# Four graph layers on one core: two edge sorts, the edge projection and the first norm and tables joined in one phase

### Which function is being tuned?

```python
edge_index = jnp.stack([src, dst])
h = jnp.maximum(_layernorm(x, axis=-1), 0.0)
x = x + _L0_gnn_ref(h, edge_index, edge_attr_18, L0_gnn_Wqkv, ...)      # qkv = h @ Wqkv + bqkv; softmax and sum by src
h = jnp.maximum(_layernorm(x, axis=-1), 0.0)
x = x + _L1_gnn_ref(h, edge_attr_64, edge_weight, edge_index, ...)      # keys: k[src] + (edge_attr_64 @ We + be); by dst
h = jnp.maximum(_layernorm(x, axis=-1), 0.0)
x = x + _L2_gnn_ref(h, L2_gnn_weight, ..., src, dst, edge_type_8)       # sum by dst of (h @ weight[rel])[src]
h = jnp.maximum(_layernorm(x, axis=-1), 0.0)
x = x + _L3_gnn_ref(h, src, dst, L3_gnn_W, ...)                         # softmax and sum by dst
```

### Which lines change?

`sort_edges`, `edge_projection` and `load_x` are replaced by one phase, `sort_all`. The src keys are counted alone, as before. Beside each step of the src scatter the engines now also project one step of edge features (without the bias, which is added to the key bias of the second layer's tables instead) and count one step of dst keys, into another half of the bank of the running table. Beside the dst scatter, once in four steps, one block of nodes is normalized and multiplied with the first layer's weights. x is loaded beside the keys, all four edge arrays are loaded once, and the segment heads of both orders are read at the end. The comparison that builds the one-hot rows of positions reads its row of numbers from PSUM (float32) instead of SBUF (bfloat16), and so does the one of the relation sums (float32 before and after). The transposed digits use one PSUM bank instead of two.

```diff
-def sort_edges(nc, C, O, label, key_dram, other_dram, attr_dram, type_dram, weight_dram, blank):
-
-    A, W = O.attrs, O.width
...
+def sort_all(nc, C, A, x, by_src, by_dst, projected, kv0, q0):
+
+
     ps = C.psum
...
+            @block.vector
+            def _(dve):
+                dve.memset(x[96:P], 0.0).then_inc(x_cleared, 1)
...
+                dve.tensor_copy(ps[:, IOTA, 0:P], C.iota[:])
...
+        def position_ones(dve, K, hi_out, lo_out, cols, ready):
+
+            dve.tensor_tensor(hi_out, ps[:, IOTA, 0:NB].unsqueeze(1).to_broadcast([P, G, NB]),
+                              bc(K.hi_b[:, cols], NB), ALU.is_equal).then_inc(ready, 1)
+            dve.tensor_tensor(lo_out, ps[:, IOTA, 0:P].unsqueeze(1).to_broadcast([P, G, P]),
+                              bc(K.lo_b[:, cols], P), ALU.is_equal).then_inc(ready, 1)
...
+        def scatter(K, attr_dram, words, beside):
+
+
+            O, A_, rec = K.order, K.order.attrs, K.rec
...
+                            beside.scalar(act, j, b, d, tail)
+                        act.wait_ge(scattered[u], turn_of(j, b) * P)
...
+                        dve.tensor_tensor(pos_i[:, u, :], base[:, u, :], rank[:, u, :], ALU.add).then_inc(pos_ready, 1)
+                        beside.vector(dve, j, b, tail)
...
+                        for d in range(PAIRS):
+                            pe.wait_ge(table_ready, n(PAIRS, d + 1))
+                            beside.tensor_table(pe, j, b, d, tail)
+                            for c in (2 * d, 2 * d + 1):
+                                last = pe.matmul(ps[0:NB, TABLE, 0:P], hot_hi[:, u, c, :], hot_lo[:, u, c, :],
+                                                 start=False, stop=False, skip_group_check=True)
+                            last.then_inc(table_moved, 1)
+                            for c in (2 * d, 2 * d + 1):
+                                pe.wait_ge(row_used[c % 2], n(4, c // 2))
+                                pe.matmul(ps[:, 2 + c % 2, 0:P], hot_hi_t[:, u, c, :], table[:, d % 2, :],
+                                          start=True, stop=True).then_inc(looked_up, 1)
+                            if ahead and d in (1, 2):
+                                turn(*ahead, d - 1)
+                            if ahead and d in (2, 3):
+                                keys(*ahead, d - 2)
+                            beside.tensor(pe, j, b, d, tail)
...
+        class FirstPass:
...
+            def vector(dve, j, b, tail):
+                u = b % 2
+                if not opening(j, b, 2):
+                    dve.wait_ge(next_used, at(j, b)(1, 0) - 1)
+                position_ones(dve, keys_of[1], next_hi[:, u], next_lo[:, u], bass.ds(at(j, b)(G, 0), G), next_ready)
...
+            def count(pe, u, tiles):
+                for c in tiles:
+                    last = pe.matmul(ps[0:NB, TABLE, P:2 * P], next_hi[:, u, c, :], next_lo[:, u, c, :],
+                                     start=False, stop=False, skip_group_check=True)
+                return last
...
+            def tensor_table(cls, pe, j, b, d, tail):
+                if opening(j, b, 1):
+                    return
+                if d == 0:
+                    pe.wait_ge(next_ready, at(j, b)(2, 0))
+                last = cls.count(pe, (b + 1) % 2, (2 * d, 2 * d + 1))
+                if d == PAIRS - 1:
+                    last.then_inc(next_used, 1)
...
+            def turn(pe, j, b, h, tail):
...
+                for i in range(2):
+                    c = 4 * h + 2 * i
+                    last = pe.transpose(ps[:, SPARE, P * i:P * i + P], feat[:, u, c:c + 2, :].rearrange("p c a -> p (c a)"), C.ident[:])
...
+            def multiply(pe):
+                for i in range(2):
+                    last = pe.matmul(ps[:, SPARE, 2 * P + 2 * H * i:2 * P + 2 * H * i + 2 * H], feat_t[:, i, :], duo_w[:], start=True, stop=True)
+                return last
...
+            def tensor(cls, pe, j, b, d, tail):
+                n = at(j, b)
+                if d == 0:
+                    if not opening(j, b, 1):
+                        pe.wait_ge(feat_taken, n(2, 0))
+                        cls.multiply(pe)
+                    cls.turn(pe, j, b, 0, tail).then_inc(feat_made, 1)
+                if d == 2:
+                    pe.wait_ge(feat_taken, n(2, 1))
+                    cls.multiply(pe)
+                    cls.turn(pe, j, b, 1, tail).then_inc(feat_made, 1)
...
+            def scalar(cls, act, j, b, d, tail):
+                n, u = at(j, b), b % 2
+                if d == 1:
+                    act.wait_ge(feat_made, n(2, 1))
+                    if not opening(j, b, 1):
+                        cls.take_products(act, 1 - u, 1)
+                    cls.take_turned(act).then_inc(feat_taken, 1)
...
+                if d == 3:
+                    act.wait_ge(feat_made, n(2, 2))
+                    act.wait_ge(feat_stored[u], turn_of(j, b) * 16)
+                    cls.take_products(act, u, 0)
+                    cls.take_turned(act).then_inc(feat_taken, 1)
...
+        scatter(keys_of[0], A["edge_attr_18"], [("seg", keys_of[0].seg, False), ("lo", keys_of[0].lo_b, False), ("idx", dst_i, True)], FirstPass)
...
+                lay_out(dve, by_dst, ps[0:NB, TABLE, P:2 * P], 1)
...
+        class SecondPass:
...
+            def vector(dve, j, b, tail):
+                if tail:
+                    return
+                if b == 0:
+                    block_x = x[:, bass.ds(j, 1), :].rearrange("p o w -> p (o w)")
+                    dve.bn_stats(out=stats[:], in_=block_x).then_inc(moments_ready, 1)
+                    dve.wait_ge(moments_ready, j * 3 + 1)
+                    dve.sem_inc(moments_begun, 1)
+                    dve.bn_aggr(out=moments[:], in_=stats[:]).then_inc(moments_ready, 1)
+                    dve.wait_ge(moments_ready, j * 3 + 2)
+                    dve.tensor_scalar(root[:, 0:1], moments[:, 1:2], LN_EPS, None, ALU.add).then_inc(moments_ready, 1)
+                if b == 1:
+                    dve.wait_ge(root_done, j + 1)
+                    dve.reciprocal(root[:, 2:3], root[:, 1:2]).then_inc(shift_ready, 1)
+                    dve.wait_ge(shift_ready, j * 2 + 1)
+                    dve.scalar_tensor_tensor(out=shift[:], in0=moments[:, 0:1], scalar=-1.0, in1=root[:, 2:3],
+                                             op0=ALU.mult, op1=ALU.mult).then_inc(shift_ready, 1)
+                if b == 3:
+                    dve.wait_ge(qkv_done, j + 1)
+                    dve.wait_ge(kv_stored, j * 16)
+                    dve.scalar_tensor_tensor(out=q0[:, bass.ds(j, 1), :].rearrange("p o w -> p (o w)"), in0=ps[:, SPARE, 0:QW], scalar=QSCALE,
+                                             in1=qkv_b[:, 0:QW], op0=ALU.mult, op1=ALU.add).then_inc(qkv_staged, 1)
+                    dve.tensor_tensor(kv_row[:], ps[:, SPARE, QW:QW + KV], qkv_b[:, QW:QW + KV], ALU.add).then_inc(qkv_staged, 1)
...
+            def tensor(pe, j, b, d, tail):
+                if tail or b != 2:
+                    return
+                if d == 0:
+                    pe.wait_ge(cur_ready, j + 1)
+                    pe.wait_ge(qkv_staged, j * 2)
+                    for k in range(2):
+                        last = pe.transpose(ps[:, SPARE, P * k:P * k + P], cur[:, P * k:P * k + P], C.ident[:])
+                    last.then_inc(cur_turned, 1)
+                if d == 2:
+                    pe.wait_ge(cur_copied, j + 1)
+                    for k in range(2):
+                        last = pe.matmul(ps[:, SPARE, 0:QW + KV], cur_t[:, k, :], qkv_w[:, k, :], start=(k == 0), stop=(k == 1))
+                    last.then_inc(qkv_done, 1)
...
+            def scalar(act, j, b, d, tail):
+                if tail:
+                    return
+                if b == 0 and d == 3:
+                    act.wait_ge(moments_ready, j * 3 + 3)
+                    act.activation(root[:, 1:2], root[:, 0:1], ACT.Sqrt).then_inc(root_done, 1)
+                if b == 1 and d == 3:
+                    act.wait_ge(shift_ready, j * 2 + 2)
+                    act.activation(cur[:], x[:, bass.ds(j, 1), :].rearrange("p o w -> p (o w)"), ACT.Relu,
+                                   bias=shift[:], scale=root[:, 2:3]).then_inc(cur_ready, 1)
+                if b == 2 and d == 1:
+                    act.wait_ge(cur_turned, j + 1)
+                    act.copy(cur_t[:], ps[:, SPARE, 0:2 * P].rearrange("p (k e) -> p k e", k=2)).then_inc(cur_copied, 1)
...
+        scatter(keys_of[1], projected, [("seg", keys_of[1].seg, False), ("lo", keys_of[1].lo_b, False), ("idx", src_i, True),
+                                        ("rel", rel_i, True), ("weight", weight, False)], SecondPass)
...
-                dve.memset(acc[:], 0.0).then_inc(cleared, 1)
+                dve.tensor_copy(ps[:, 7, 0:P], C.iota[:]).then_inc(cleared, 1)
+                dve.wait_ge(cleared, 1)
...
```

(144 more changed lines are left out.)

686 lines of the change are left out of this document (342 added, 344 removed).

### Where does the old version spend its time?

How to read it: one execution, slowest core, us unless ns; L and a number is a source line. 1 busy time by engine, 2 the same in 40 slices (tenths; PEclk the granted TensorE clock), 3 DMA queues, 4 the chain that set the end, 5 groups by cost and what they waited for, 6 DMA issues and landing times. The chain is left out here.

```text
span 9415.9 us, 145453 instructions
## 1 busy us (share of the span) xinstructions
PE 6793.6 (72%) x33108; PEld 4843.0 (51%) x33109; DVE 5377.0 (57%) x15215; ACT 3541.4 (38%) x10620; POOL 5521.9 (59%) x5197
## 2 busy tenths in 40 slices
PE   5888876888857989994777777568655554677774
PEld 3656665655544666662455555455334342444453
DVE  7655536655545777776799999621122223445445
ACT  0222221222224766671466666223100001567662
POOL 0777751677754767660577777100477771677771
PEclk9999996555559999997999999779877775677777
DMA  3111132111114555551566666201334441344442
GB/s 137 16 16 16 16 97 88 25 27 27 27 25 113 139 136 139 136 130 45 149 175 174 174 171 177 71 10 61 116 101 104 103 104 32 88 100 102 100 100 41
DMA packets 1008534, 849.80 MB, mean 90 GB/s; under 512 B 756062, under 2 KB 833195, under 8 KB 1004425
## 3 DMA queue, kind: packets, MB, share of 16 engines
q0 software_dynamic: 262032, 658.85, 25.5%
q1 hardware_dynamic: 715421, 155.45, 8.3%
q10 hardware_dynamic: 30634, 30.87, 0.9%
HBM read 724.10 MB, written 120.67 MB: 90 GB/s over the span
## 5 line engine op out<-in xcount | busy, mean ns | idle before, releaser
L885 POOL DMA_INDIRECT edges_kv<-kv,edges_rec x1712 | 1992.8, 1164 | 1007.6 <-issue 510.9
L995 PE MATMUL banks<-edges_kv,edges_hot 128*128 128x288 f32 (+2 forms) x5136 | 1611.5, 465 | 676.2 <-DVE edges_kv L1233 474.4
L995 PEld LDWEIGHTS banks<-edges_kv,edges_hot 128*128 128x128 f32 x5136 | 1081.9, 221 | 1072.6 <-issue 541.1
L1388 POOL DMA_INDIRECT edges_rows<-rel,edges_rec x856 | 865.9, 1012 | 986.3 <-DMA edges_rec<-by_dst_records 738.9
L885 POOL DMA_INDIRECT edges_kv<-feat,edges_rec x856 | 919.0, 1074 | 484.2 <-issue 255.6
L380 POOL DMA_INDIRECT by_src_records<-sort_src_rec,sort_src_pos_i x808 | 831.7, 1029 | 448.1 <-issue 434.4
L380 POOL DMA_INDIRECT by_dst_records<-sort_dst_rec,sort_dst_pos_i x808 | 836.1, 1035 | 440.0 <-issue 422.7
L1404 PE MATMUL banks<-edges_rows,edges_hot 128*128 128x256 f32 x1712 | 654.3, 549 | 493.4 <-DMA edges_rows<-rel,edges_rec 480.2
L1225 DVE TENSOR_TENSOR acc<-edges_pair_sums,acc 128x288 f32 (+2 forms) x1284 | 559.8, 436 | 586.8 <-DMA edges_kv<-feat,edges_rec 435.6
L1404 PEld LDWEIGHTS banks<-edges_rows,edges_hot 128*128 128x128 f32 x1712 | 449.9, 275 | 697.8 <-issue 439.3
L1093 ACT ACTIVATE edges_off<-columns,edges_column 128x128 bf16<-128x128 f32 x2568 | 784.8, 390 | 1.2 <-issue 1.2
(11 more groups left out here) (382 smaller groups left out, 13324.5 us busy)
## 6 DMA issues: line engine op xcount, KB each, us to landing
edges_kv<-kv,edges_rec POOLq DMA_INDIRECT x1712
edge_proj_feat<-in_edge_attr_dram SPq DMA_DIRECT2D x100, 256.0 KB
rel<-tables_stage SPq DMA_DIRECT2D x25, 1008.0 KB
by_dst_records<-by_dst_blank ACTq DMA_DIRECT2D x1, 17120.0 KB, 78.3
edges_rec<-by_dst_records SPq DMA_DIRECT2D x107, 160.0 KB
edges_rows<-rel,edges_rec POOLq DMA_INDIRECT x856
edges_kv<-feat,edges_rec POOLq DMA_INDIRECT x856
by_src_records<-sort_src_rec,sort_src_pos_i POOLq DMA_INDIRECT x808, 2.1
```

The source lines that it names most:

```text
L885: pool.indirect_dma_start(kv[:, r, c, 0:koff + DIM], None, tab, bass.IndirectOffsetOnAxis(ap=reci[:, r, c, idx:idx + 1], axis=0)).then_inc ...
L995: last = pe.matmul(ps[:, 6 + m % 2, 0:OW], hot[:, b % 2, c, :], kv[:, b % BUFS, c, koff:koff + OW], start=(c % 2 == 0), stop=(c % 2 == 1))
L1388: pool.indirect_dma_start(rows[:, b, c, :], None, tab, bass.IndirectOffsetOnAxis(ap=reci[:, b, c, idx:idx + 1], axis=0)).then_inc(gathered ...
```

### How fast was the old version?

| what | us |
|---|---|
| measured time, median of 3 (9410.97 to 9416.98) | 9415.97 |
| profiled execution, its own time | 9417.96 |
| its span | 9415.9 |
| 1332 to 1490 us (projection): busy PE / DVE / ACT / POOL | 140.16 / 42.89 / 59.10 / 55.73 |
| 1514 to 1657 us (counting dst): busy PE / DVE | 103.56 / 142.75 |
| 300 to 1200 us (src scatter): busy PE / DVE / ACT / POOL | 748.24 / 523.85 / 233.36 / 688.23 |
| 2787 to 2910 us (first norm and tables): busy PE / DVE / ACT / POOL | 55.52 / 38.11 / 23.20 / 0.95 |

### What was expected?

GpSimd was taken to set the pace where the change acts, about 10.7 us a scatter step. The sum was 9416 - 332 - 111 - 55 - 55 + 80 = 8943, say 8945 us, range 8850 to 9060.

### Faster or slower?

Change in run time: -3.0%.

The kernel takes 9139.59 us after the change (median of 8 runs, 9131.03 to 9143.43) against 9417.7 us before; the ratio is 0.9699, with a 95% interval of 0.9688 to 0.9709. That is 278 us less, where 471 us less were forecast.

A forecast was written before the change was run, and what follows sets the result against it.

The forecast's parts named there:

- The stages that went: Between src and dst scatter 332 of 350 us go; at first norm and tables 111 of 127; second segment-head reading costs 10.
- The iota in PSUM: Comparison reading its iota from PSUM stretches no scatter: 55 us off the dst scatter, another 55 us off the relation gathers.
- The src step: Src scatter step with projection and counting added: 11.5 us expected instead of about 10.7, GpSimd then waiting, plus 80 us.
- The strongest way to the other side: Chains of both scatter passes become the limit at 13.3 us a step, about 9440 us in all; chance of slower 0.03.
- The size of TensorE's part: Work added to TensorE in each src scatter step: about 2.7 us, from the table's durations.
- The start: Before the first src scatter: loading x beside the keys gives 10 us.

The follow-up runs named there:

- run 72: Not a run number: 72 counts issues over 1.1 us in the kernel after the change with the iota back in SBUF; that kernel took 9254.91 us.

### Why the forecast of 8945 us was wrong, and the direction right

The change makes the kernel 278 us faster because the work of two stretches without scatters now runs beside the scatters: 364 us between the last src and the first dst scatter (edge projection, loads, counting of dst keys) became 28 us, and 146 us between the last dst scatter and the first layer's first gather (norm and tables) became 34 us. Together that is 448 us. Two stages that GpSimd paces, the dst scatter and the relation gathers, became 58 and 57 us shorter. Against this the src scatter, which took in the projection and the counting, grew by 289 us, from 1087 to 1375 us. The forecast had allowed 80 us for that growth, from 10.7 to 11.5 us a step, and this one term is the miss: with 289 in its place the sum is 8945 + 209 = 9154 us, within 15 us of what was measured.

**The stages that went: right.** The forecast took off 332 us between the scatters, and 336 went; 111 us at the first norm and tables less 10 us for reading the segment heads, and 111.5 went.

**The iota in PSUM: right, and shown by itself for the relation gathers and for most of the dst scatter.** The forecast was 55 us each for the dst scatter and the relation gathers, because the comparison with both inputs in SBUF stretched one issue in eight from 0.96 to 1.81 us; the stages lost 58 and 57 us, and no dst scatter took more than 0.973 us. With only the iota put back in SBUF the long issues returned (up to 1.96 us in the dst scatter), the dst scatter took 36 us longer and the relation gathers 59 us. The other 22 us of the dst scatter did not come back: in that run 72 issues were longer than 1.1 us, against 99 in the kernel before, and all together took 814.0 us instead of 836.1 (773.5 with the iota in PSUM). The Trainium skill, "SBUF — State Buffer", section "SBUF: two separate sides", says that VectorE and GpSimd share a pair of ports as an exclusive lock, which a VectorE operation with two SBUF inputs holds against a GpSimd operation that reads SBUF. The stretched issues agree with it, and so does their absence when one input lies in PSUM.

**The src step: wrong.** The forecast set it at 11.5 us: a chain of 8.9 us before, and of the added 1.6 us of VectorE, 2.7 us of TensorE and 1.2 us of ScalarE only a part on it. The step took 13.6 us (1375.4 us for 101 steps), because TensorE had become the limit, and it also stood still for a while in every step. It works in program order, and the added pieces stand between its table lookups, for which VectorE waits. From 300 to 1500 us it was busy, by the profile, for 1077.3 us of 1200 and waited 122.5 us for the one-hot rows of the dst keys, which VectorE builds only when the positions of a step are done. So a step is 12.2 us of TensorE's work, against 8.9 us before the change (748.24 of 900 us busy), and 1.4 us of a wait that the forecast put at nothing.

Taking pieces away shows the same sum. With the projection in a phase of its own the step fell by 2.4 to 11.2 us, 9.7 us of work and the same 1.4 us of waiting. With the counting in a loop of its own it fell by 1.3 to 12.3 us: the wait for the one-hot rows went, with 0.6 us of work, but 0.7 us of waiting for the projection's features came. With the second half of the projection moved into the wait, behind the last lookups, and the feature load issued ahead of the record load, the same work took 12.4 us a step, 12.3 of them busy, and the kernel 9031 us, 0.9571 of the time before on the same chip, against 0.9699 for the change as it was made. The move without the reordered load gave only 13.2 us a step, since in every other step TensorE then waited, mostly about 1.1 us and at times 3 us, for features that stood behind a load waiting for older scatters. The strongest way to the other side that the forecast named, steps of 13.3 us in both passes, came true in the src pass alone; the dst scatter took 10.2 us a step.

**The size of TensorE's part: too low.** Of the 2.7 us, 1.7 us were projection, from the separate phase, where its twelve matmul records a step took 172.6 us of TensorE in 101 steps. (This counts records that overlap twice; the busy rows of the kernel before, 140.16 and 103.56 us, give 2.4 us for both additions.) Beside the scatter the same records took 348.0 us, 3.4 us a step, because a record of the product took 428 ns instead of 278. In a phase by itself, slowed by an addition on VectorE in each step, the record took 422 ns at a granted clock of 0.50, the 1.2 GHz level; in the same phase without the additions it took 273 ns at 0.99, the 2.4 GHz level. So the records beside the scatter are as long as those at the lower level. A busy time taken at the upper level did not hold there. Of TensorE's busy time the projection took 2.5 us a step (12.2 less 9.7).

**The start: a small miss.** Loading x beside the keys was to give 10 us; the first scatter came 1.8 us earlier. VectorE had the keys ready at 34.4 us, but the barrier held it until 57.6 us, while SyncE was still issuing loads of x and of weights.

So joining all phases was not all gain. With the projection in a phase of its own and the rest as changed, the kernel took 0.9596 of the time before, against 0.9699: the projection costs 246 us beside the scatter and 154 us alone. The counting came out near even, 133 us beside it and 143 us alone.

What stays open: why fewer issues of the dst scatter were long when the iota was put back; why TensorE had the lower clock level beside the scatter and in the slowed phase, where the profile has it busy nearly all the time; and shifts of -20 and +13 us in the later stages, whose code changed only by the bias that is added to the second layer's keys. The stretch from the first layer's gathers to the relation gathers took between 3752 and 3776 us in the profiles of the kernels with the change.

### What carries over to other kernels?

Work that is put beside a paced loop is free only where its engine waits: look at each engine's program order, and put the piece where the engine stands idle, not between a producer and the instruction that another engine is waiting for. Add up what that engine is busy for in a step and what it waits for there, and price the piece at the clock level of the stretch that it moves into, not at that of a dense phase. See which loads queue behind which waits. Where GpSimd's indirect transfers set the pace, look for single long issues among short ones, and for the VectorE instruction that runs at the same time.

### What did the runs show of the hardware that was not expected?

TensorE's records do not change there: a projection product's median is 421 ns from 300 to 500 us and from 700 to 1500 us, and a src step takes 13.8 and 13.6 us. In the separate phase at 0.99 the mean was 273 ns, and in the paced one at 0.50 it was 422 ns.

The products of the keys, of 128 columns in bfloat16, tell the level too. In the src scatter they start 0.10 to 0.11 us apart. In the first layer, where the row shows 1.00 (2945 to 2960 us), four products of the same shape, of 219 ns each, take 0.39 us together, so they start 0.06 us apart (the last line):

```profile
402.69 0.31 PE L556 MATMUL banks<-ident_b,sort_halves 128*128 128x128 bf16 x1
402.79 0.31 PE L556 MATMUL banks<-sort_ident_hi,sort_halves 128*128 128x128 bf16 x1
402.90 0.31 PE L556 MATMUL banks<-ident_b,sort_halves 128*128 128x128 bf16 x1
403.01 0.31 PE L556 MATMUL banks<-sort_ident_hi,sort_halves 128*128 128x128 bf16 x1
...
2949.91 0.39 PE L1109 MATMUL banks<-ident_b,edges_lo_b 128*128 128x128 bf16 x4
```

The Trainium skill, "TensorE: Matmul & The Clock Gate", section "Wait — 56ns, not 53.3ns?", gives 106.7 ns from start to start for 128 columns at 1.2 GHz and 55.6 ns at 2.4 GHz. Both spacings of this trace agree with it, so from 300 to 500 us the src scatter ran at the lower level, whatever the row shows. The same page, section "Seeing it yourself", warns that the recorded clock events are not always to be trusted; here it was the stretch before the first of them that misled.
